# The inverse's diagonal blocks: block transposes on VectorE in place of transfers through memory, and new due times for the first stage

## The chip, the cores and the metric

One core of a Trainium2 chip. The metric is the device time of one execution in microseconds. Engines are called PE (TensorE), DVE (VectorE), ACT (ScalarE), POOL (GpSimd) and SP (SyncE, which here only issues transfers).

## The reference

Two layers on x of shape (2, 512, 256) in fp32. The change touches only the first part, a gated delta-rule attention (16 key heads, two value heads each, width 128):

```
q, k, v, z, b, a = projections of x;  q, k, v through a causal convolution of 4 taps, then SiLU
beta = sigmoid(b);  g = -exp(A_log) * softplus(a + dt_bias), summed along a chunk
M    = strictly lower part of (k*beta) k^T * exp(g_i - g_j)       per chunk
Tinv = (I + M)^-1                                                 per chunk
u = Tinv (v*beta);  w = Tinv (k*beta*exp(g));  then a scan over the chunks:
  v_new = u - w S;  o = (q*exp(g)) S + attn v_new;  S = S*exp(g_last) + kdecay^T v_new
out = rmsnorm(o * silu(z)) @ W_out
```

Behind it come a feed-forward with ternary weights, a second attention, a second feed-forward and a mixture of 8 experts, in later stages that this change leaves alone (two feed-forwards' weights are prepared in this stage, and the first feed-forward's products are its filler at the end).

## The kernel before

The kernel takes chunks of 128 tokens. A head pair k (one key head, two value heads, here called head) has 16 matrices of 128x128: CM[p, m, i], m = value head and token block, p the partition. Td holds the inverses of the diagonal 32x32 blocks: 4 blocks on the 4 quarters of the partitions, 16 matrices side by side, 512 elements a partition.

Stage one (`gdn`) runs 16 heads. Each engine has streams, one per kind of work and head (`v_key`, `v_query`, `v_value`, `v_inverse`, `v_recur`, `v_finish` on DVE, `pe_*` on PE, and so on). A stream yields a due time before each piece, and `in_order` (lines 85 to 98) merges the streams of an engine by due time, `TURN * k` plus the table's number (tables `FIRST` for head 0, `AT`, `FINAL` for head 15, `START` for what is done once; a piece whose due time lies before that of the piece ahead of it in its stream follows that one at once). The result is a fixed order of instructions on each engine; the times themselves do nothing, an instruction runs when its semaphores allow. The inverse of head k + 1 runs beside the recurrence of head k, whose steps are named with their index: S[i], og[i], R[i] on DVE; TR[i], AV[i], SU[i], KS[i] on PE; z projections zp, output transposes oTp, output products wout.

The inverse before, for head k:
- DVE multiplies the scores by the decay into CM (line 981).
- SP (`sp_blocks`, lines 503 to 525) writes the block columns of CM to memory (cm_d, two transfers) and reads the 16x16 diagonal blocks back, transposed so that one partition holds one block of one matrix: blk, 8 transfers of 16 KB.
- DVE substitutes (`v_inverse`, 18 steps, lines 1024 to 1031): 7 rows in pairs of product and sum for the two 8x8 halves, then 4 steps that join them to 16x16. Result tb, 128 blocks on 128 partitions.
- SP writes tb to memory (t_d, line 519), waits for it and for a memset of Td by POOL (`pool_inverse`, line 1139), and reads it back as diagonal 16x16 blocks of Td: 8 transfers (line 525).
- PE and the others grow the inverse from 16 to 32 (P16, line 597, which waits for Td; TU16), 64 (P32, TU32) and 128 (P64, PU64, U64b). DVE: U0 (transpose of Td into Ud), T16, U16, UBd, U32. Ud is a buffer of its own, blk one of 272 elements a partition.

Of the kernel before, what the change touches and what calls it, by code (L numbers as in the profile page):

```python
# [384 lines left out]
def gdn(nc, a, c, pair, bank, sb, dram, m):  # L385
# [117 lines left out]
    def sp_blocks(sp, k):  # L503
        yield at(k)["cm"]
        sp.wait_ge(*s["CM"](1, k))
        for half in halves:
            sp.dma_start(cm_d[half, :, :], CMf[half, :, half]).then_inc(s["cm_out"].sem, 16)
# [1652 lines left out]
```

## Time and profile before

| | us |
|---|---|
| median of 3 runs (lowest, highest) | 1553.54 (1552.95, 1556.1) |
| the profiled execution, span | 1551.7 |
| PE busy | 1401.1 |
| DVE busy | 1046.9 |
| ACT busy | 865.6 |
| POOL busy | 534.3 |
| middle: head 2's P16 to head 14's | 235.07 to 1043.93 |

The span is the time from the first to the last instruction of the one profiled execution, on its one core; its own time is not given apart from it. A matmul in fp32 appears as two records, so "x8" are four matmuls. Idle time of an engine stands with what ended it. "Clock" is the TensorE clock that was granted, as a share of 2.4 GHz.

### The profile page before, as it was taken

The numbers are of one execution on the slowest core, as the hardware profiler recorded it, in microseconds if no ns is written. First come the engines' busy times: TensorE is split into PE (matmuls) and PEld (weight loads), VectorE is DVE, ScalarE is ACT, GpSimd is POOL, SyncE is SP. The second block draws the span as 40 slices with busy tenths as digits, with TensorE's granted clock in tenths as the row PEclk, the third lists the DMA queues.
The fourth block names the chain that finished last, engine by engine and source line by source line (L and its number), as shares of the span: only waits on it lengthen the run. The fifth ranks groups of instructions, "written<-read, shape, count | busy, mean of one in ns | idle before, by whom it ended". The sixth has DMA issues, their size and how long they took to land. (4 is left out here: it accounts for less than half of the span.)

```text
span 1551.7 us, 35674 instructions
## 1 busy us (share of the span) xinstructions
PE 1401.1 (90%) x13996; PEld 1045.2 (67%) x13996; DVE 1046.9 (67%) x2132; ACT 865.6 (56%) x1740; POOL 534.3 (34%) x562
## 2 busy tenths in 40 slices
PE   4569999999999999999999999999899977998998
PEld 3335767777776777777677777777578754555855
DVE  4887686877868687786858778686735544773344
ACT  5555656666666665666666666666355316676210
POOL 1872332342323233233323323333335446541100
PEclk9678999999999999999999999999989988999999
DMA  5112020201202021020102102110311130002100
GB/s 168 37 49 59 9 39 16 67 22 20 41 14 38 16 67 29 13 46 21 27 16 66 29 13 45 23 25 21 91 36 44 41 89 1 1 1 52 31 14 14
DMA packets 142486, 56.39 MB, mean 36 GB/s; under 512 B 109776, under 2 KB 134992, under 8 KB 142064
## 3 DMA queue, kind: packets, MB, share of 16 engines
q1 hardware_dynamic: 133424, 48.20, 13.4%
q10 hardware_dynamic: 8896, 5.91, 1.2%
q8 instruction: 113, 1.85, 0.5%
q14 instruction: 53, 0.43, 0.1%
HBM read 37.11 MB, written 16.97 MB: 35 GB/s over the span
## 5 line engine op out<-in xcount | busy, mean ns | idle before, releaser
L1153 POOL TENSOR_TENSOR og<-og,sz 128x256 f32<-128x256 f32 x128 | 93.3, 729 | 518.8 <-DVE og L1096 300.9
L690 PE MATMUL banks<-wz,xT 128*128 128x256 f32 x512 | 129.2, 397 | 13.8 <-DVE yacc L1116 13.8
L943 DVE SCALAR_TENSOR_TENSOR Yv<-banks,cwall,Yv 128x511 f32<-128x511 f32 (+2 forms) x192 | 130.3, 740 | 7.5 <-ACT Yv L783 7.4
L542 PE MATMUL banks<-wv,xT 128*128 128x512 f32 x256 | 121.5, 619 | 11.1 <-DVE Yv L943 9.6
L761 PE MATMUL banks<-wo,oT 128*128 128x256 f32 x512 | 123.8, 385 | 0.0
L542 PE MATMUL banks<-wqk,xT 128*128 128x512 f32 x256 | 121.7, 610 | 0.2 <-DVE Yk L943 0.2
L690 PEld LDWEIGHTS banks<-wz,xT 128*128 128x128 f32 x512 | 96.3, 196 | 36.6 <-issue 23.9
L930 ACT ACTIVATE junk<-og 128x512 f32<-128x512 f32 x64 | 40.6, 634 | 121.1 <-POOL og L1153 121.1
L1160 POOL TENSOR_TENSOR rn<-ss,c_half 128x4 f32<-128x4 f32 x64 | 64.5, 1007 | 122.0 <-DVE ss L1110 122.0
L761 PEld LDWEIGHTS banks<-wo,oT 128*128 128x128 f32 x512 | 93.6, 192 | 11.9 <-issue 0.7
L734 PE MATMUL banks<-V,A 128*128 128x128 f32 x512 | 85.8, 290 | 9.1 <-ACT V L910 9.1
L542 PEld LDWEIGHTS banks<-wv,xT 128*128 128x128 f32 x256 | 48.1, 198 | 61.6 <-issue 61.5
L1882 DVE TENSOR_REDUCE mx<-banks 128x1 f32<-128x128 f32 (+3 forms) x128 | 57.4, 487 | 43.5 <-PE banks L1805 43.1
L1082 DVE TENSOR_TENSOR St<-Sd,banks 128x256 f32<-128x256 f32 x64 | 26.9, 420 | 84.6 <-PE banks L739 84.6
L1125 POOL TENSOR_TENSOR E<-E,nsk 128x1024 f32<-128x1024 f32 x32 | 60.0, 1897 | 68.8 <-DVE nsk L970 51.3
L1107 DVE TENSOR_REDUCE ss<-junk 128x4 f32<-128x512 f32 x64 | 43.8, 684 | 56.9 <-ACT junk L930 56.9
L734 PEld LDWEIGHTS banks<-V,A 128*128 128x128 f32 x512 | 69.3, 191 | 18.5 <-ACT V L910 14.0
L542 PEld LDWEIGHTS banks<-wqk,xT 128*128 128x128 f32 x256 | 48.5, 196 | 43.4 <-issue 41.9
L935 ACT ACTIVATE oT<-banks,nw 128x512 f32<-128x512 f32 x64 | 44.4, 694 | 58.9 <-PE banks L753 58.9
L910 ACT COPY V<-banks 128x256 f32<-128x256 f32 x128 | 47.8, 374 | 48.2 <-PE banks L721 48.1
L943 DVE SCALAR_TENSOR_TENSOR Yk<-banks,cwall,Yk 128x511 f32<-128x511 f32 (+2 forms) x96 | 64.5, 740 | 6.1 <-ACT Yk L783 6.1
L721 PEld LDWEIGHTS banks<-R,UB 128*128 128x128 f32 x384 | 55.5, 193 | 19.3 <-issue 12.0
(380 smaller groups left out, 3663.2 us busy)
## 6 DMA issues: line engine op xcount, KB each, us to landing
cm_d<-CM SPq DMA_DIRECT2D x32, 256.0 KB, 4.0
wqk<-in_L_attn_W_qkvz SPq DMA_DIRECT2D x8, 512.0 KB, 4.6
wv<-in_L_attn_W_qkvz SPq DMA_DIRECT2D x8, 512.0 KB, 4.2
wz<-in_L_attn_W_qkvz SPq DMA_DIRECT2D x16, 256.0 KB, 2.9
wo<-in_L_attn_W_out SPq DMA_DIRECT2D x16, 256.0 KB, 3.1
blk<-cm_d SPq DMA_DIRECT2D x128, 16.0 KB, 1.8
t_d<-tb SPq DMA_DIRECT2D x16, 128.0 KB, 1.7
Td<-t_d SPq DMA_DIRECT2D x128, 16.0 KB, 1.9
```

The source lines that it names most:

```text
L542: ins = pe.matmul(bank[b][:, :], xT[:, d, b * S + of_batch, :], w[:, d, :], start=(d == 0), stop=(d == KD - 1))
L690: ins = pe.matmul(bank[7][:, b * 256:(b + 1) * 256], xT[:, d, b * S + q, :], wz[:, d, :], start=(d == 0), stop=(d == KD - 1))
L721: ins = pe.matmul(pV[:, h * DH:(h + 1) * DH], UB[k % 2][:, h * NT + n, :], R[b][:, h, :] if q else vn[k % 2][:, n, h, :], start=True, stop ...
L734: ins = pe.matmul(pK[:, h * DH:(h + 1) * DH], A[k % 2][:, h, n, :], V0[b][:, h, :], start=True, stop=True)
L761: ins = pe.matmul(bank[7][:, b * D:(b + 1) * D], oT[:, b, h, :], wo[k % 2][:, h, :], start=(h == 0), stop=(h == VR - 1))
L910: act.copy(V0[b][:, :, :], bank[6][:, 0:256].rearrange("p (h d) -> p h d", h=VR)).then_inc(s["V0"].sem, 1)
L935: act.activation(oT[:, :, :, :], bank[7][:, :].rearrange("p (b h t) -> p b h t", b=B, h=VR), ACT.Copy, scale=m["nw"][:, 0:1]).then_inc(s[" ...
L943: v.scalar_tensor_tensor(y, bank[b][:, 0:T - j], conv_w(k, t)[:, 3 - j:4 - j], y, ALU.mult, ALU.add).then_inc(s["tap"].sem, 1)
L1125: pool.tensor_tensor(E[:, h, :, :], E[:, h, :, :], nsk[:, h, :].unsqueeze(2).to_broadcast([P, NT, P]), ALU.mult).then_inc(s["nE"].sem, 1)
L1153: pool.tensor_tensor(og[:, n, :, :], og[:, n, :, :], sz[q % 2][:, b, :].rearrange("p (h d) -> p h d", h=VR), ALU.mult).then_inc(s["osz"].s ...
L1160: pool.tensor_tensor(rn[:, q, :, :], ss[:, q, :, :], c["neghalf"][:, 0:B * VR].rearrange("p (b h) -> p b h", b=B), ALU.pow).then_inc(s["rn ...
L1882: v.tensor_reduce(x[:, t, g:g + 1], top[i % 2][:, 0:(t + 1) * P], AX, ALU.max).then_inc(s["mx"].sem, 1)
```

## The change

SP's stream `sp_blocks` and POOL's `pool_inverse` go, with the two buffers in memory. Five or six DVE instructions come in their place. Before the substitution: four transposes in 32x32 blocks, one for each quarter of the partitions, turn the four diagonal 32x32 blocks of the 16 matrices into blk (now 528 elements a partition), so that a partition stands for one of the two 16x16 halves of one matrix and holds its values from both halves of the block's other side, and one copy_predicated picks those on the diagonal (constant `odd`). After it: one product spreads tb to two halves, of which a constant (`own`, 1 or 0) keeps one, and one transpose writes Td whole, zeros included. Ud now lies in blk's memory, so blk(k) waits for the last readers of Ud(k-1). Three small instructions make the constants at the start.

```diff
+        pairs = blk[:, 0:512].rearrange("p (i b j) -> p i b j", b=2, j=16)
+        bu = blk[:, :].rearrange("p (u x) -> p u x", u=2)[:, :, 0:256].rearrange("p u (i j) -> p u j i", j=32)[:, :, 0:8, :]
-        bu, tu, b16, t16 = two(blk), two(tb), sixteen(blk), sixteen(tb)
+        tu, b16, t16 = two(tb), pairs[:, :, 0, :].rearrange("p i j -> p j i"), sixteen(tb)
+        apart = t512[:, :].rearrange("p (c b i) -> p c b i", b=2, i=16)
+        yield at(k)["blk"]
+        v.wait_ge(*s["CM"](1, k))
+        if k:
+            v.wait_ge(*s["TU32p"](0, k - 1))
+            v.wait_ge(*s["UBd"](0, k - 1))
+        for g in quarters:
+            ins = v.transpose(pairs[g, :, :, :].rearrange("p i b j -> p i (b j)"), CMf[g, :, g].rearrange("p m (b i) -> p i b m", b=2))
+        ins.then_inc(s["blk"].sem, 1)
+        v.wait_ge(*s["blk"](0, k))
+        v.copy_predicated(pairs[:, :, 0, :], c["odd"][:, :].unsqueeze(2).to_broadcast([P, 16, 16]), pairs[:, :, 1, :]).then_inc(s["blk"].sem, 1)
...
+        yield at(k)["base"]
+        v.tensor_tensor(apart, t16.rearrange("p i c -> p c i").unsqueeze(2).to_broadcast([P, 16, 2, 16]), c["own"][:, :].unsqueeze(1).unsqueeze(3).to_broadcast([P, 16, 2, 16]), ALU.mult).then_inc(s["wide"].sem, 1)
+        v.wait_ge(*s["wide"](0, k))
+        if k:
+            v.wait_ge(*s["Tf"](0, k - 1))
+        else:
+            v.wait_ge(*s["pact"](3))
+        v.transpose(Td[:, :, :].rearrange("p m (b c) -> p c b m", b=2), apart.rearrange("p c b i -> p c (b i)")).then_inc(s["base"].sem, 1)
         yield at(k)["U0"]
-        v.wait_ge(*s["base"](7, k))
+        v.wait_ge(*s["base"](0, k))
```

All numbers of `AT`, `FIRST`, `FINAL` and `START` are new; `TURN` (69.84) stays. A few of `AT`: wqk 137.01 to 77.24, P16 52.55 to 47.47, KS -180.04 to -2.13, pw1 to pw3 -356.83, 3.65, -120.68 to 42.83, 42.83, 44.5, w1 46.29 to 55.46, sub1 to sub3 -26.51, -98.52, -78.75 to 34.75, 43.12, 48.38, new blk 34.75 and base 50.78. Merged, they give these orders in a middle turn (k the head of the recurrence, j = k + 1 that of the inverse; read from AV[0] and og[0] on):

```
PE before   AV0 SU0 oTp3(k-1) pw0-3 TR1 wout3(k-1) E0 E1 AV1 SU1 KS2 E2 E3 zp1 TR2 AV2 SU2 KS3 oTp0 TR3 P16 P16x wout0 vT0 vT1 AV3 SU3 KS4 vT2 vT3 TU16
PE after    AV0 SU0 oTp3(k-1) pw0 TR1 wout3(k-1) E0 E1 AV1 SU1 KS2 E2 E3 pw1 pw2 TR2 pw3 zp1 AV2 SU2 KS3 P16 oTp0 P16x TR3 wout0 AV3 SU3 KS4 vT0 vT1 TU16
DVE before  og0 sub0-3 y3(k-1) S1 og1 R2 red0 w1 S2 og2 R3 w2 w3 U0 y0 S3 og3 R4 red1 T16 U16 UBd
DVE after   og0 blk sub0 sub1 S1 sub2 og1 R2 y3(k-1) red0 sub3 base S2 og2 R3 w1 w2 w3 U0 S3 og3 R4 y0 red1 T16
```

At the start, ACT's order was two casts (qc0, qc1) with an Abs and a Sign, xT, qc2 to qc5; it becomes qc0 to qc5, xT. DVE's k1 k2 k3, then quantisation with two comparisons, becomes k1 k2, quantisation with two comparisons, k3. In the last turn (head 15's inverse beside head 14's recurrence) the orders are

```
PE before   zp0 TR0 qT QK AV0 SU0 pv0-3 oTp3 TR1 wout3 AV1 SU1 KS2 zp1 TR2 AV2 SU2 KS3 oTp0 TR3 pw0-3 wout0 AV3 SU3 KS4 P16 P16x vT0-3 zp2 TU16 TR4 f0_0 P32
PE after    TR0 zp0 pv0-3 AV0 qT SU0 oTp3 TR1 wout3 AV1 SU1 KS2 QK TR2 zp1 AV2 pw0 pw1 SU2 KS3 oTp0 TR3 pw2 pw3 wout0 AV3 SU3 KS4 P16 P16x vT0-3 TR4 zp2 AV4 TU16 P32 f0_0
DVE before  AT0 AT1 sub0 sub1 S0 og0 sub2 sub3 y3 S1 og1 R2 red0 v1 S2 og2 R3 v2 v3 w1-3 U0
DVE after   blk sub0-2 S0 og0 v1-3 S1 og1 R2 y3 nq AT0 red0 sub3 S2 og2 R3 base AT1 w1-3
```

## Rows read from the trace of the kernel before

**Rows 1.** The page: busy us, share of the span and instructions.
```profile
PE 1401.1 (90%) x13996; PEld 1045.2 (67%) x13996; DVE 1046.9 (67%) x2132; ACT 865.6 (56%) x1740; POOL 534.3 (34%) x562
```
**Rows 2.** Windows: us, then busy PE, PEld, DVE, ACT, POOL; clock; DMA share.
```profile
0.00:102.19 102.19, 52.27 (x211) 33.42 (x211) 71.65 (x127) 51.82 (x79) 53.36 (x33) 0.78 0.30 86
235.07:1043.93 808.86, 774.39 (x8929) 596.77 (x8928) 609.81 (x1238) 509.89 (x1081) 265.22 (x289) 1.00 0.15 31
1043.93:1116.00 72.07, 63.97 (x720) 49.26 (x721) 50.37 (x100) 38.41 (x87) 26.18 (x26) 0.96 0.12 22
1116.00:1150.00 34.00, 30.62 (x538) 24.71 (x537) 14.89 (x28) 16.82 (x37) 6.39 (x6) 0.82 0.29 95
```
**Rows 3.** PE's groups, 235.07 to 1043.93: busy us, mean ns | idle before, releaser.
```profile
L690 PE MATMUL banks<-wz,xT 128*128 128x256 f32 x384 | 94.1, 388 | 7.4 <-DVE yacc L1116 7.4
L734 PE MATMUL banks<-V,A 128*128 128x128 f32 x384 | 64.5, 291 | 8.0 <-ACT V L910 8.0
L753 PE MATMUL banks<-c_ident,og 128*128 128x128 f32 x192 | 29.2, 275 | 5.3 <-ACT sz L886 5.3
L580 PE MATMUL banks<-Yq,Yk 128*128 128x128 f32 x192 | 24.6, 281 | 3.0 <-ACT sq L827 3.0
L597 PE MATMUL banks<-Td,CM 32*32 32x32 f32 x1536 | 16.4, 194 | 10.3 <-issue 6.6 <-DMA Td<-t_d 3.7
```
**Rows 4.** Timeline of PE: start us, us; oTp[0] (TR[3] follows), P16, vT0.
```profile
503.85 0.63 PE L753 MATMUL banks<-c_ident,og 128*128 128x128 f32 x4 [0.44 <-ACT sz L886]
...
504.94 1.07 PE L597 MATMUL banks<-Td,CM 32*32 32x32 f32 x103
...
509.93 1.04 PE L591 MATMUL banks<-c_ident,Yv 128*128 128x128 f32 x8
```
**Rows 5.** Timeline of DVE: v taps, og[0], sub first and last, S[1], R[2].
```profile
481.56 4.02 DVE L943 SCALAR_TENSOR_TENSOR Yv<-banks,cwall,Yv 128x511 f32<-128x511 f32 x6
...
489.49 0.41 DVE L1098 TENSOR_SCALAR og<-banks 128x256 f32<-128x256 f32 x1
490.43 0.29 DVE L1025 TENSOR_TENSOR t<-blk,tb 128x2 f32<-128x2 f32 x1 [0.53 <-DMA blk<-cm_d]
...
496.90 0.69 DVE L1031 TENSOR_REDUCE tb<-t 128x64 f32<-128x512 f32 x1
...
498.23 0.42 DVE L1086 COPY St<-banks 128x256 f32<-128x256 f32 x1
...
498.89 0.60 DVE L1075 SCALAR_TENSOR_TENSOR R<-banks,tab,vn 128x128 f32<-128x128 f32 x2
```
**Rows 6.** Timeline of SP's queue, the same turn.
```profile
499.34 3.75 SPq L525 DMA_DIRECT2D Td<-t_d  x8
```
**Rows 7.** DVE's groups by shape, whole span.
```profile
L1048 DVE COPY UB<-Ud 32x512 f32<-32x512 f32 x64 | 39.5, 617 | 1.2
L1057 DVE STREAM_TRANSPOSE UB<-banks 32x512 f32<-32x512 f32 x32 | 22.9, 714 | 37.5 <-ACT Tf L870 20.2 <-PE banks L647 17.3
L1028 DVE TENSOR_TENSOR t<-blk,tb 128x512 f32<-128x512 f32 x16 | 16.9, 1057 | 0.6
L1037 DVE COPY_PREDICATED Td<-c_lo,banks 128x512 f32<-128x512 int32 x16 | 11.6, 722 | 5.4 <-PE banks L597 5.4
L1586 DVE TENSOR_TENSOR qk<-qk,qk_parts 128x640 f32<-128x640 f32 x8 | 6.6, 854 | 2.2 <-ACT qk_parts L1618 2.2
```
**Rows 8.** Timelines of ACT and DVE in the start: casts, comparisons.
```profile
28.20 2.00 ACT L1180 CAST UB<-og 128x1024 bf16<-128x1024 f32 x2
...
52.42 5.86 DVE L1213 TENSOR_TENSOR vn<-vn,qthr 128x1024 bf16<-128x1024 bf16 x2
```
**Rows 9.** Timeline of PE in the last turn: zp1, pw0 to pw3, P16.
```profile
1104.17 3.62 PE L690 MATMUL banks<-wz,xT 128*128 128x256 f32 x8 [3.57 <-DVE yacc L1116]
...
1113.55 5.37 PE L542 MATMUL banks<-wv,xT 128*128 128x512 f32 x8 [1.35 <-DVE Yv L943]
...
1122.32 1.29 PE L597 MATMUL banks<-Td,CM 32*32 32x32 f32 x128
```

More of the change, by code:

```diff
@@ L139, in psum @@
     return [pair[i // 2][:, i % 2, :] for i in range(8)], pair
-PREP = {"px": -B, "pwba": -1, "psmall": -3, "pcw": -1, "cwp": 1, "cwe": 1, "iota": 2, "const": 15, "pln": 3 + NT, "prs": 1, "pxTp": NT, "pxT": NT, "pba": 1, "pgate": 9, "pact": 4, "pgsum": 1, "pgT": 1, "pgp": 5, "pg_d": -6}
+PREP = {"px": -B, "pwba": -1, "psmall": -3, "pcw": -1, "cwp": 1, "cwe": 1, "iota": 2, "const": 18, "pln": 3 + NT, "prs": 1, "pxTp": NT, "pxT": NT, "pba": 1, "pgate": 9, "pact": 4, "pgsum": 1, "pgT": 1, "pgp": 5, "pg_d": -6}
 def constants(nc):
@@ L152, in constants @@
     c["lo16"] = con("lo16", [P, C], I32)
+    c["odd"], c["own"] = con("odd", [P, 8], I32)[:, 0:1], con("own", [P, 8])[:, 0:2]
     c["neghalf"], c["poshalf"] = c["half"][:, 0:16], c["half"][:, 16:32]
@@ L203, in on_vector @@
         ch.step(v.tensor_scalar(t[4][:, :], col[:, :], 4, None, ALU.logical_shift_right))
+        ch.step(v.tensor_copy(c["odd"][:, :], t[3][:, 0:1]))
+        ch.step(v.tensor_copy(c["own"][:, 1:2], t[3][:, 0:1]))
+        ch.step(v.tensor_scalar(c["own"][:, 0:1], c["own"][:, 1:2], -1.0, 1.0, ALU.mult, ALU.add))
         for name in ("lo16",):
@@ L337 @@
 AT = {
[11 rows of a table removed]
[10 rows of a table added]
+    "wout1": 12.5, "y": 20.11, "RECUR": 92, "STEP": 8.67, "OUT": 19.14, "blk": 34.75,
 }
 FIRST = {
[11 rows of a table removed]
[10 rows of a table added]
+    "wout1": 16.13, "y": 20.2, "RECUR": 89.35, "STEP": 8.95, "OUT": 19.08, "blk": 40.52,
 }
 FINAL = {
[10 rows of a table removed]
-    "ogn": -264.95, "oTp": 1.55, "oT": 10.53, "wout0": 9.53, "wout1": -178.5, "y": 18.53, "RECUR": 95.11, "STEP": 8.31, "OUT": 20.41,
[10 rows of a table added]
+    "wout1": 13.62, "y": 22.49, "RECUR": 92.46, "STEP": 8.31, "OUT": 19.02, "blk": 32.3,
 }
 START = {
[5 rows of a table removed]
[5 rows of a table added]
 }
@@ L386, in gdn @@
     s = signals(nc, {
-        "wqk": -2, "wv": -1, "wz": -1, "wo": -1, "gl": -2, "cm_out": -2, "blk": -8, "tu_out": -1, "base": -8,
[1 row of a table added]
         "proj": 8, "Ep": 4, "kTp": 2, "KK": 2, "qTp": 2, "QK": 2, "vTp": 4, "P16p": 1, "T16p": 1, "P32p": 1, "TU32p": 1, "P64p": 2, "U64p": 2,
@@ L409, in gdn @@
     E, CM, A = sb("E", [P, VR, NT, P]), sb("CM", [P, VR, NT, P]), many("A", 2, [P, VR, NT, P])
-    Td, Ud, P2, Tf, P4 = (placed(n, [P, HC, w]) for n, w in (("Td", C), ("Ud", C), ("P2", C), ("Tf", 2 * C), ("P4", 2 * C)))
+    Td, P2, Tf, P4 = (placed(n, [P, HC, w]) for n, w in (("Td", C), ("P2", C), ("Tf", 2 * C), ("P4", 2 * C)))
+    blk = sb("blk", [P, 528])
+    Ud = blk[:, 0:HC * C].rearrange("p (m i) -> p m i", i=C)
     UB = many("UB", 2, [P, HC, P])
@@ L415, in gdn @@
     sk, nsk = sb("sk", [P, VR, NT]), sb("nsk", [P, VR, NT])
-    blk, tb = sb("blk", [P, 272]), sb("tb", [P, 272])
+    tb = sb("tb", [P, 272])
     t512, p8 = sb("t512", [P, 512]), sb("p8", [P, 8, 8])
@@ L422, in gdn @@
     oT = sb("oT", [P, B, VR, P])
-    cm_d, t_d = dram("cm_d", [P, HC, 2 * C]), dram("t_d", [P, 16, 16])
     Wq = a["L0_attn_W_qkvz"].rearrange("(k p) (h n) -> p k h n", p=P, n=QKVZ)
@@ L501, in sp_weights @@
         sp.dma_start(wo[k % 2][:, :, :], Wo[:, k, :, :]).then_inc(s["wo"].sem, 16)
[L503 to L507, printed above, removed]
-        sp.wait_ge(*s["cm_out"](1, k))
-        if k:
-            sp.wait_ge(*s["sub"](17, k - 1))
-        else:
-            sp.wait_ge(*s["zero"](2))
-        for q in range(8):
-            rows = slice(q * 16, (q + 1) * 16)
-            cols = slice(q % 4 * 16, (q % 4 + 1) * 16)
-            sp.dma_start(blk[rows, 0:256].rearrange("m (j i) -> m j i", i=16), cm_d[rows, :, cols].rearrange("j m i -> m j i")).then_inc(s["blk"].sem, 16)
-        yield at(k)["base"]
-        sp.wait_ge(*s["sub"](17, k))
-        sp.dma_start(t_d, tb[:, 0:256].rearrange("p (i c) -> p i c", c=16)).then_inc(s["tu_out"].sem, 16)
-        sp.wait_ge(*s["tu_out"](0, k))
-        sp.wait_ge(*s["TU0"](0, k))
-        for q in range(8):
-            rows = slice(q * 16, (q + 1) * 16)
-            cols = slice(q % 2 * 16, (q % 2 + 1) * 16)
-            sp.dma_start(Td[rows, :, cols], t_d[rows, :, :].rearrange("m i c -> i m c")).then_inc(s["base"].sem, 16)
     def pe_project(pe, k, t, name):
@@ L624, in pe_inverse @@
         yield at(k)["P16"]
-        pe.wait_ge(*s["base"](7, k))
+        pe.wait_ge(*s["base"](0, k))
         pe.wait_ge(*(s["Eexp"](3, k + 1) if k + 1 < HK else s["AT"](1, k)))
@@ L858, in act_inverse @@
         else:
-            act.wait_ge(*s["zero"](4))
+            act.wait_ge(*s["zero"](2))
         for g in range(2):
@@ L979, in v_key @@
                 v.wait_ge(*s["P64p"](1, k - 1))
-                v.wait_ge(*s["cm_out"](1, k - 1))
             v.tensor_tensor(CM[:, h, :, :], pair3, E[:, h, :, :], ALU.mult).then_inc(s["CM"].sem, 1)
@@ L1020, in v_inverse @@
             if i == 1:
-                v.wait_ge(*s["blk"](7, k))
-                if k:
-                    v.wait_ge(*s["tu_out"](0, k - 1))
+                v.wait_ge(*s["blk"](1, k))
             t3 = t512[:, 0:2 * i * i].rearrange("p (u c j) -> p u c j", u=2, c=i)
@@ L1045, in v_inverse @@
         else:
-            v.wait_ge(*s["zero"](4 + k))
+            v.wait_ge(*s["zero"](3 + k))
         for g in quarters:
@@ L1130, in pool_key @@
         pool.tensor_tensor(nrm[:, :], nk[:, :], c["poshalf"][:, 0:NT], ALU.pow).then_inc(s["nrm"].sem, 1)
-    def pool_inverse(pool, k):
-        yield at(k)["zero"]
-        if k:
-            pool.wait_ge(*s["TU32p"](0, k - 1))
-            pool.wait_ge(*s["UBd"](0, k - 1))
-        else:
-            pool.wait_ge(*s["pact"](3))
-        pool.memset(Td[:, :, :], 0.0).then_inc(s["TU0"].sem, 1)
     def pool_recur(pool, k):
@@ L1397, in act_forward @@
             if n == 0:
-                act.wait_ge(*s["sub"](17, LAST))
+                act.wait_ge(*s["base"](0, LAST))
             elif n == 8:
@@ L1440, in v_forward @@
                 v.wait_ge(*s["P64p"](1, LAST))
-                v.wait_ge(*s["cm_out"](1, LAST))
             elif n == 8:
@@ L1460, in on_sync @@
     def on_sync(sp):
-        streams(sp, (sp_rows, sp_weights, sp_blocks), (start["sp"], sp_ternary), (sp_forward, sp_second))
+        streams(sp, (sp_rows, sp_weights), (start["sp"], sp_ternary), (sp_forward, sp_second))
     def on_vector(v):
@@ L1471, in pool_fill @@
         yield START["fill2"]
-        pool.memset(blk[:, :], 0.0).then_inc(s["zero"].sem, 1)
         pool.memset(Tf[:, :, :], 0.0).then_inc(s["zero"].sem, 1)
@@ L1479, in on_gpsimd @@
     def on_gpsimd(pool):
-        streams(pool, (pool_key, pool_inverse, pool_recur, pool_finish), (start["pool"], pool_fill, pool_ternary), (pool_parts, pool_forward))
+        streams(pool, (pool_key, pool_recur, pool_finish), (start["pool"], pool_fill, pool_ternary), (pool_parts, pool_forward))
     def on_scalar(act):
```

81 rows, old and new, of tables (AT, ATTN, FINAL, FIRST) are left out of this document.

## The prediction

> **What bounds the kernel now.** I read the busy shares first. TensorE (PE) is busy 90% of the span, VectorE (DVE) 67%, GpSimd (POOL) 34% [rows 1]. The average hides three stretches, so I took busy time by window, cut at starts of P16 (the first one of the inverse that needs Td): the start to head 0's P16, twelve turns in the middle, and the two windows of the last turn [rows 2]. In the middle a turn is 808.86 / 12 = 67.4 us and PE is busy 774.4 of 808.9 us, so it idles 2.9 us a turn. At the start and in the last turn PE idles far more and its granted clock is below full (0.78 at the start, 0.96 and 0.82 in the last turn). The groups of PE's instructions then say who ends its idle time in the middle: 7.4 us yacc before zp, 8.0 V0 before AV, 5.3 sz before oTp, 3.0 the squares before QK, and 10.3 before P16 [rows 3]. Only the last belongs to the transfers that go: 3.7 us wait for Td from memory, 6.6 are gaps inside P16 that wait for nothing the profile shows. So 0.86 us a turn, 13 us in all: that is what is to be had directly in the middle.
>
> **Why so little: the round trip is off PE's path.** In the turn at 480 to 560 us, DVE ends the scores' last piece and og[0] at 489.9, starts the substitution at 490.4 and ends it at 497.6 [rows 5]. SP issues the eight Td transfers from 499.34 for 3.75 us [rows 6], and P16 starts at 504.94 [rows 4]. PE fills the time between with decays, z projections and the recurrence. The transfers cost latency, not an engine; their replacement costs DVE time, and DVE is in order: it carries the recurrence (S, R) as well.
>
> **Removed.** 32 + 128 + 16 + 128 DMA issues on SP, a POOL memset of Td a turn. Neither queue is anyone's bound; without them SP's loads of weights and of g only come earlier. I cost this at nothing in the middle.
>
> **Added on DVE, per head.** (a) Four transposes of 32x512. The same form from PSUM takes 714 ns [rows 7], and four on different partitions run one behind the other: 2.85. (b) copy_predicated over 256 elements: half of the 722 ns for 512, and a fixed part: 0.45. (c) One product of 512 elements with strided operands, 1.06 like L1028. (d) One transpose of 128x512, 0.71 by the 714. With the waits between, 5.1 us a head, of which 3.3 stand ahead of the substitution and 1.85 behind it. DVE has room as a total (609.8 of 808.9 us in the middle [rows 2]); the question is the order.
>
> **The middle, walked through.** By the new tables DVE does, after og[0] at 489.9: blk 3.35, sub0 and sub1, S[1], sub2, og[1], R[2], y, red, sub3, base, and only then S[2]. The substitution is 7.15 (490.43 to 497.59), S, og, R together 1.26 (498.23 to 499.49) [rows 5], y 0.6, red with its wait for the squares 1.1, base 1.85: Td is ready at 489.9 + 3.35 + 7.15 + 1.26 + 0.6 + 1.1 + 1.85 = 505.2. In the new PE order P16 stands ahead of oTp[0] and TR[3]; these two took 504.94 - 503.85 = 1.1 us [rows 4], so today's P16 start of 504.94 answers to 503.85 in the new order. The chain is 1.35 us later, but the 0.86 us of wait and gap that today follow are covered by the new wait: +0.5. Second, S[2] and R[3] are late behind base, so the w taps (w1 to w3, now all behind R[3]; six took 4.0 in the rows of v) end at about 510.8 and their SiLU at 511.5. PE reaches vT0, today at 509.93 [rows 4, 5], at about 511.0, with oTp, TR, AV, SU and KS now ahead of it and the gap inside P16 gone: +0.5. On the other side the wait of zp (0.6 a turn) goes, because zp[1] now stands behind R[2]; but TR[2] waits there for R[2] about as long. Whatever is behind (T16, U16, TU32, P64) is 1 to 2 us earlier than now and PE never waited for it. Sum +0.9 (rounded from +1.0 with small waits at AV that fall away) a turn; 13 turns between head 1's and head 14's P16: +12. Bounds: if the four transposes run at the 617 ns of the 32x512 copies [rows 7], -0.4 a turn; if the SiLU is just in time, another -0.5: 0. Upward see rival C.
>
> Is a rule against it? The transposes of (a) read the scores with 512 bytes from element to element, (d) writes with 128 bytes. What the trace shows: a product of two SBUF operands with 32 or 64 bytes between elements takes 1057 ns for 512 elements, one of 640 packed elements 854, that is 683 for 512: 1.55 times as long [rows 7]. No row has a transpose with such a stride. The Trainium skill (Advanced Engine Details and Errata, SBUF Cachelines) says the same in general: accesses that each fall on another 16-byte line pay a penalty. By another page of it (Vector Engine (DVE) Microarchitecture Reference, The reshape front-end and per-opcode configuration) the transpose keeps one element per cycle and lane; that is the form that the 714 ns show. I take 714 as the nearest row and keep the stride as rival C.
>
> **The start.** Up to head 0's P16 (102.19) PE is busy 52 of 102 us and DVE 72 [rows 2]; from 41 us on DVE is nearly full, so its order decides. Gain: P16.0 need no longer wait for two round trips. But AT stands ahead of the substitution in both orders, and it, not blk, was late; behind the substitution today come v taps, quantisation and w taps before U0 anyway. Loss: the new ACT order puts all six casts ahead of the xT copies that feed the first projections; four casts of 1.0 us [rows 8] that had come behind them now come ahead, and their input lands late. Then k3 stands behind two comparisons that took 5.9 us [rows 8]; what follows from k3 (SiLU, transposes, nk) loses its cover. And 5 us of new DVE work on a full DVE. Against this, q taps fill a wait for POOL. Sum +3, bounds -1 (all of it under the slow POOL chain) and +9.
>
> **The last turn.** Here PE has too little to fill with. It waits 3.57 for yacc before zp at 1104, because y and og stand behind the whole substitution, and 1.35 before pw at 1113.55, which then takes 5.37 us in a window whose clock is 0.96 on the mean, with falls to half in it [rows 2, 9]; P16 runs at 1122.32. In the new order S[0] comes behind sub2, v taps before S[1], QK is held back as filler, pw0 and pw1 come right behind AV[2], and Td needs no memset and no memory. Walking both engines from AV[7] of head 13 with the same durations I get P16 of head 15 at about 1115 and the transposes of v about 7 us earlier; then P32 to U64b with one filler (f0_0) and less half clock, 2 more: -9. Bounds -3 (the filler order only) to -14.
>
> **Sum.** Middle +12, start +3, end -9: +6 on the profiled span of 1551.7 (the page gives no other time of that execution) is 1557.4. The median shown, 1553.54, is 1.8 above the span, which I add: 1559.
>
> **Rivals.**
> B, the waits go and nothing comes in their place: if base is done 1.5 us sooner than I reckon, P16 finds Td and TR[2] finds R[2]; then PE loses neither the 0.86 before P16 nor the 0.6 of zp. For it speaks that both sit on one DVE chain, so one shorter step gives both back, and that the new order was free to choose where P16 stands; against it, that my sum of rows leaves base 1.3 us late. It decides below 2 us for blk. 13 x 1.48 = -19, end -9, start +3: 1551.7 - 25 + 1.8 = 1528.
> C, the strides: 1.55 times for the five transposes is 5 x 0.39 = 2.0 us a turn more on the chain on which PE waits, 13 x 2.0 = +26: 1585. It decides wherever a transpose costs over 0.9. This is the side of slower; its mechanism is one, the read pattern, its place the two chains before and behind the substitution. It is what the skill's line rule would make of this kernel.
> D, nothing: in the middle P16's wait only changes its name (DVE for DMA), and start and end cancel (+4, -4): 1553.5. For it speaks PE at 96% of the middle; against it the long idle times of the last turn, which are easily had.
>
> **How the numbers follow.** Forecast 0.42, B 0.29, C 0.12, D 0.17. What a measurement of this kernel can tell from no change is about 0.2%, 3.1 us. The forecast's own range is 1549 to 1569; of its 0.42, 0.28 lie above 1556.6, 0.07 within and 0.07 below 1550.4. Slower: 0.28 + 0.12 + 0.03 of D = 0.43. Faster: 0.29 + 0.07 + 0.03 of D = 0.39. Same: 0.07 + 0.11 = 0.18. The range reaches to B and to C: 1529 to 1583.
>
> **What would show it.** In the trace after, by steps: the transposes of blk (714 ns each, or 1.1 us: C); in the middle, what ends PE's idle before P16 (DVE, 1 to 2.5 us a turn: the forecast; 0: B), before TR[2] (R) and before the transposes of v (ACT); DVE busy a turn from 50.8 to 56; the turn at 68.3 (B: 65.9, C: 70.3); head 0's P16 at 105; the stretch from head 14's P16 to the end 9 us shorter. The forecast is wrong if the turn is shorter than 67.4, that is if DVE's chain was not what P16 waited for, or if the start costs or gives more than 9.

## The result, and the profile after

Measured: 1587.41 us median (1582.63 to 1590.07) against 1553.24 (1552.79 to 1556.1), 1.0216 times as long, interval 1.0196 to 1.0237. The prediction was 1559 (1529 to 1583): slower was right, the size was not, and the time lies outside the range. The profiled execution took 1586.14 us, its span is 1584.4; all sums below are made against spans, 1584.4 - 1551.7 = +32.7.

The page of the kernel after, then windows of it, with the columns of [rows 2]. The first three answer to the first three there; the last two are neighbouring turns:

```profile
PE 1400.0 (88%) x13996; PEld 1038.5 (66%) x13996; DVE 1125.5 (71%) x2247; ACT 857.9 (54%) x1738; POOL 549.0 (35%) x545
```
```profile
0.00:100.33 100.33, 47.02 (x195) 30.81 (x195) 65.98 (x126) 47.85 (x74) 49.73 (x30) 0.81 0.24 78
242.63:1084.13 841.50, 784.02 (x8928) 596.03 (x8929) 671.90 (x1321) 506.03 (x1080) 275.88 (x276) 0.99 0.06 17
1084.13:1157.82 73.69, 67.91 (x751) 53.27 (x751) 59.82 (x119) 39.27 (x90) 30.01 (x28) 0.98 0.17 51
...
384.27:453.65 69.38, 64.41 (x744) 48.93 (x744) 55.98 (x111) 42.30 (x90) 23.13 (x23) 1.00 0.06 17
453.65:523.93 70.28, 65.91 (x744) 50.19 (x744) 56.15 (x111) 42.09 (x90) 21.52 (x23) 0.98 0.03 9
```

The middle has 841.50 / 12 = 70.1 us a turn, 67.4 before. PE idles 57.5 us in the twelve turns, 34.5 before: 4.8 a turn against 2.9. Its busy time rose as well, from 64.5 to 65.3 a turn. Who ends PE's idle time now, against [rows 3] (PE's groups of the middle):

```profile
L700 PE MATMUL banks<-R,UB 128*128 128x128 f32 x288 | 53.0, 310 | 10.1 <-DVE R L1072 10.0
L576 PE MATMUL banks<-Td,CM 32*32 32x32 f32 x1536 | 19.2, 200 | 31.4 <-DVE Td L1028 31.4
L550 PE MATMUL banks<-c_ident,Yq 128*128 128x128 f32 x96 | 15.1, 279 | 15.6 <-ACT Yq L767 15.6
```

The waits before zp, AV, oTp and QK are gone. In their place P16 waits 2.6 us a turn for Td from DVE, TR[2] 0.8 for R, and the transposes of q 1.3 for their SiLU. The prices stand in DVE's groups by shape, against [rows 7]:

```profile
L1002 DVE STREAM_TRANSPOSE blk<-CM 32x512 f32<-32x512 f32 x64 | 67.3, 1052 | 0.7
L1028 DVE STREAM_TRANSPOSE Td<-t 128x512 f32<-128x512 f32 x16 | 16.8, 1052 | 0.6
L1022 DVE TENSOR_TENSOR t<-tb,c_own 128x512 f32<-128x512 f32 x16 | 16.4, 1025 | 0.5
L1031 DVE STREAM_TRANSPOSE blk<-Td 128x512 f32<-128x512 f32 x16 | 11.3, 705 | 0.0
L1005 DVE COPY_PREDICATED blk<-c_odd,blk 128x256 f32<-128x256 int32 x16 | 7.1, 442 | 0.6
```

The five transposes with a stride (elements that do not lie side by side) take 1052 ns each, the packed one of the same length 705. I had entered 714 for all.

DVE's timeline in the turn read shows the new stretch, from og[0] to blk, and from the substitution's last sum to Td; PE's timeline beside it ends with P16, to be read against [rows 4]:

```profile
506.84 0.41 DVE L1095 TENSOR_SCALAR og<-banks 128x256 f32<-128x256 f32 x1
507.17 4.24 DVE L1002 STREAM_TRANSPOSE blk<-CM 32x512 f32<-32x512 f32 x4
511.44 0.45 DVE L1005 COPY_PREDICATED blk<-c_odd,blk 128x256 f32<-128x256 int32 x1
...
520.25 0.69 DVE L1020 TENSOR_REDUCE tb<-t 128x64 f32<-128x512 f32 x1
...
521.77 1.01 DVE L1022 TENSOR_TENSOR t<-tb,c_own 128x512 f32<-128x512 f32 x1
522.82 1.06 DVE L1028 STREAM_TRANSPOSE Td<-t 128x512 f32<-128x512 f32 x1
523.73 0.41 DVE L1079 TENSOR_TENSOR St<-Sd,banks 128x256 f32<-128x256 f32 x1
```
```profile
516.67 0.71 PE L700 MATMUL banks<-R,UB 128*128 128x128 f32 x4 [0.86 <-DVE R L1072]
...
521.12 0.59 PE L682 MATMUL banks<-St,Yq 128*128 128x256 f32 x2
523.93 0.75 PE L576 MATMUL banks<-Td,CM 32*32 32x32 f32 x64 [2.22 <-DVE Td L1028]
```

A second, smaller thing is in the two neighbouring turns above: one of them has a granted clock of 0.98 and 1.5 us more of PE time. Windows around the P16 that starts at 453.65, after 2.69 us of idle, show where:

```profile
453.65:455.15 1.50, 1.50 (x95) 1.29 (x99) 1.50 (x5) 0.12 (x1) 0.90 (x2) 1.00 0.00 0
455.15:458.15 3.00, 3.00 (x69) 2.67 (x56) 3.00 (x6) 2.17 (x7) 2.00 (x2) 0.50 0.02 5
```

The clock is granted at half (1.2 GHz) for some 3 us shortly behind the idle time, beginning within the small matmuls of P16. In the middle seven of twelve turns have it, in the kernel before one. That is where PE's 0.8 us more of busy time a turn come from, as far as these windows show.

### The profile page after: what moved, and what is told of

Its sections match the earlier page's. It is cut to its first block and busy times, and to the rows that moved or that the text cites. A ratio compares the mean times of both kernels' runs of the same rounds, so it can differ in the third digit from the quotient of the medians.

```text
span 1584.4 us, 35419 instructions
## 1 busy us (share of the span) xinstructions
PE 1400.0 (88%) x13996; PEld 1038.5 (66%) x13996; DVE 1125.5 (71%) x2247; ACT 857.9 (54%) x1738; POOL 549.0 (35%) x545
## 5 line engine op out<-in xcount | busy, mean ns | idle before, releaser
L521 PE MATMUL banks<-wqk,xT 128*128 128x512 f32 x256 | 127.5, 623 | 6.0 <-DVE Yk L922 6.0
L1149 POOL TENSOR_TENSOR rn<-ss,c_half 128x4 f32<-128x4 f32 x64 | 75.3, 1177 | 162.3 <-DVE ss L1107 162.3
L740 PE MATMUL banks<-wo,oT 128*128 128x256 f32 x512 | 128.6, 397 | 0.0
L669 PE MATMUL banks<-wz,xT 128*128 128x256 f32 x512 | 121.3, 380 | 1.5 <-DVE yacc L1113 1.5
L740 PEld LDWEIGHTS banks<-wo,oT 128*128 128x128 f32 x512 | 99.4, 202 | 18.5 <-issue 6.2
L881 ACT ACTIVATE QS<-banks,tab 128x128 f32<-128x128 f32 x192 | 60.0, 368 | 48.4 <-DVE R L1072 47.7
L914 ACT ACTIVATE oT<-banks,nw 128x512 f32<-128x512 f32 x64 | 44.5, 695 | 75.9 <-PE banks L732 75.7
L713 PE MATMUL banks<-V,A 128*128 128x128 f32 x512 | 82.6, 284 | 2.1 <-ACT V L889 2.0
L700 PE MATMUL banks<-R,UB 128*128 128x128 f32 x384 | 68.5, 303 | 13.6 <-DVE R L1072 13.4
L713 PEld LDWEIGHTS banks<-V,A 128*128 128x128 f32 x512 | 73.1, 192 | 10.2 <-ACT V L889 2.7
L1153 POOL TENSOR_TENSOR og<-og,rn 128x512 f32<-128x512 f32 x64 | 76.5, 1195 | 4.9
```

What stands on the lines that cost most here:

```text
L521: ins = pe.matmul(bank[b][:, :], xT[:, d, b * S + of_batch, :], w[:, d, :], start=(d == 0), stop=(d == KD - 1))
L669: ins = pe.matmul(bank[7][:, b * 256:(b + 1) * 256], xT[:, d, b * S + q, :], wz[:, d, :], start=(d == 0), stop=(d == KD - 1))
L700: ins = pe.matmul(pV[:, h * DH:(h + 1) * DH], UB[k % 2][:, h * NT + n, :], R[b][:, h, :] if q else vn[k % 2][:, n, h, :], start=True, stop ...
L713: ins = pe.matmul(pK[:, h * DH:(h + 1) * DH], A[k % 2][:, h, n, :], V0[b][:, h, :], start=True, stop=True)
L740: ins = pe.matmul(bank[7][:, b * D:(b + 1) * D], oT[:, b, h, :], wo[k % 2][:, h, :], start=(h == 0), stop=(h == VR - 1))
L881: ins = act.activation(QS[b][:, h, :], bank[4 + b][:, 256 + h * DH:256 + (h + 1) * DH], ACT.Copy, scale=tab[:, k, EG, h, n:n + 1])
```

## Experiments

"Middle" is the mean of twelve turns, from head 2's P16 to head 14's; the kernel before has 67.4, the changed kernel 70.1. Ratios are against the kernel before, timed beside each run (medians 1551.73, 1549.17, 1552.89). Windows and turns come from one profiled execution of each kernel.

A turn is PE's busy time plus its idle time, so the runs told below can be laid side by side. All in us a turn, in the middle; the last column is the time at half clock.

| kernel | turn | PE busy | PE idle | half clock |
|---|---|---|---|---|
| before | 67.4 | 64.5 | 2.9 | 0.3 |
| changed | 70.1 | 65.3 | 4.8 | 2.0 |
| without strides | 68.2 | 64.8 | 3.4 | 1.7 |
| transposes, old order | 74.8 | 66.8 | 8.0 | 9.1 |
| transfers, new order | 74.0 | 66.0 | 8.0 | 7.2 |
| P16 and base later | 69.7 | 65.2 | 4.5 | 0.9 |
| both moves | 69.1 | 65.6 | 3.5 | 3.1 |
| POOL's packing | 67.8 | 64.9 | 2.9 | 1.4 |
| packing and both moves | 66.0 | 64.6 | 1.4 | 0.9 |

**The stride taken away.** The transposes read and write packed elements; nothing else differs.

```diff
-            ins = v.transpose(pairs[g, ...], CMf[g, :, g].rearrange("p m (b i) -> p i b m", b=2))
+            ins = v.transpose(pairs[g, ...], CMf[g, :, :].rearrange("p m x -> p (m x)")[:, 0:512].rearrange("p (i b m) -> p i b m", b=2, m=16))
-        v.transpose(Td[:, :, :].rearrange("p m (b c) -> p c b m", b=2), ...)
+        v.transpose(Td[:, :, :].rearrange("p m x -> p (m x)").rearrange("p (c b m) -> p c b m", b=2, m=16), ...)
```

> The five block transposes per head read and write the same number of elements, but side by side: the four of blk read 512 packed elements of CM, the one of Td writes packed. The values are therefore no longer the inverse's; only the access pattern of five instructions a head differs from the changed kernel. Theory S (the stride is the price): each falls from 1052 to about 710 ns, DVE's chain is 1.7 us a turn shorter, the wait before P16 falls from 2.6 to about 0.9 us, the turn from 70.1 to 68.4 us, the time from 1587 to 1587 - 13 x 1.7 = 1565 us. Rival T (the order costs it, not the price): the instructions get shorter but PE then waits for R or V instead, the turn stays above 69.5 and the time above 1580. Rival U (32x512 transposes are slow for another reason, e.g. reading SBUF where the 714 ns read a PSUM bank): they stay at 1050 and the time at 1587.

Measured: 1554.79 us, 1.0027 (1.0010 to 1.0044), span 1556.2, middle 68.2. DVE's groups of the whole span, then the middle's window and PE's waits in it:

```profile
L1002 DVE STREAM_TRANSPOSE blk<-CM 32x512 f32<-32x512 f32 x64 | 44.8, 700 | 0.7
...
L1028 DVE STREAM_TRANSPOSE Td<-t 128x512 f32<-128x512 f32 x16 | 11.4, 711 | 0.5
```
```profile
239.40:1057.60 818.20, 777.90 (x8928) 595.14 (x8928) 651.58 (x1321) 506.23 (x1080) 275.82 (x276) 0.99 0.06 17
```
```profile
PE banks L576 <- DVE Td L1028: 24.3, 12, 2.4
PE banks L550 <- ACT Yq L767: 15.6, 12, 1.3
```

352 and 341 ns a piece are gone, and with them 28.2 us of span: nearly all that the change had lost. Theory S holds and took more than its 22 us. Its second half does not: P16 still waits 24.3 / 12 = 2.0 us. The 1.9 us that the turn lost came off three places: 0.6 at P16, 0.8 at TR[2], whose wait for R is gone, and 0.5 of PE's busy time (784.02 to 777.90). So a shorter DVE chain gives back its time wherever PE waited for it, not at the one wait that I had watched.

**The price by itself.** A stretch of its own behind stage one, one line for each pattern; S elements of 4 bytes from one to the next:

```diff
+    for _ in range(4):
+        ch.step(v.transpose(mo[:, 0:512].rearrange("p (a b) -> p a b", b=32), mi[:, 0:512 * S].rearrange("p (a b s) -> p a b s", s=S, b=32)[:, :, :, 0]))
```

> The changed kernel with a stretch of its own behind stage one, in which DVE runs block transposes and copies of 512 fp32 elements a partition, four times each and one behind the other, with 4, 8, 16, 32, 64 and 128 bytes from element to element on the reading side, and the same on the writing side. Theory S (a stride costs a transpose as it costs a product): packed 0.70 us, from some stride on 1.05 us on either side, copies as well. Open: where it begins (8, 16 or 32 bytes), whether both sides together cost twice, and whether 512 bytes cost more than 32.

With the added stretch the kernel took 1701.05 us (one execution); only the rows of the stretch are read. No other engine runs beside it. The groups; in order: transposes that read with 4, 8, 16, 128 bytes from element to element, that write with 8, 16, 128, that read and write with 32; copies that read with 8, 16, 128; the changed kernel's read of 32 partitions by itself.

```profile
L109 DVE STREAM_TRANSPOSE mo<-mi 128x512 f32<-128x512 f32 x4 | 2.8, 711 | 0.1
L111 DVE STREAM_TRANSPOSE mo<-mi 128x512 f32<-128x512 f32 x4 | 2.8, 712 | 0.1
L113 DVE STREAM_TRANSPOSE mo<-mi 128x512 f32<-128x512 f32 x4 | 4.3, 1078 | 0.1
L119 DVE STREAM_TRANSPOSE mo<-mi 128x512 f32<-128x512 f32 x4 | 4.2, 1043 | 0.1
L121 DVE STREAM_TRANSPOSE mo<-mi 128x512 f32<-128x512 f32 x4 | 2.9, 712 | 0.1
L123 DVE STREAM_TRANSPOSE mo<-mi 128x512 f32<-128x512 f32 x4 | 4.3, 1078 | 0.1
L129 DVE STREAM_TRANSPOSE mo<-mi 128x512 f32<-128x512 f32 x4 | 4.2, 1040 | 0.1
L131 DVE STREAM_TRANSPOSE mo<-mi 128x512 f32<-128x512 f32 x4 | 4.5, 1118 | 0.1
L135 DVE COPY mo<-mi 128x512 f32<-128x512 f32 x4 | 1.7, 428 | 0.1
L137 DVE COPY mo<-mi 128x512 f32<-128x512 f32 x4 | 2.5, 616 | 0.1
L141 DVE COPY mo<-mi 128x512 f32<-128x512 f32 x4 | 2.6, 638 | 0.1
L147 DVE STREAM_TRANSPOSE mo<-mi 32x512 f32<-32x512 f32 x4 | 4.1, 1032 | 0.1
```

It is a step: nothing at 8 bytes, 1.5 times from 16 on, either side, 128 bytes no more than 16, both sides hardly more than one (1118; at 32 bytes reading alone takes 1092, writing alone 1099). Packed, a transpose that reads SBUF takes 711 where the row of 714 reads PSUM, so the memory it reads from is not the cause. Nor is work of other engines beside it, since here there is none. The Trainium skill (Advanced Engine Details and Errata, SBUF Cachelines) says that a line of 16 bytes needs at least two accesses for full speed; these rows agree, since at 8 bytes two fp32 share a line and at 16 none do.

**Order against mechanism.** First the transposes in the old order, then the transfers in the new one.

```diff
-AT, FIRST, FINAL, START: the changed kernel's numbers
+AT, FIRST, FINAL, START: the numbers before, "blk" as "sub0", "base" right behind sub3
```

> The transposes with all due times of the kernel before; blk stands right ahead of the substitution, base right behind it (both behind og[0], ahead of y3 and S1). Theory S: Td is ready at og[0] + 4.7 + 7.2 + 2.1, about 1 us before the place where PE reaches P16, so PE no longer waits for Td; but S[1] and R[2] come 6.8 us later than in the kernel before, and TR[2] waits for R[2] some 4 us: turn 71 us, time 1553 + 13 x 3.5 + small = about 1600. Rival T (the new order is what costs, the transposes are cheap): the turn is 67.4 or less and the time 1555 or less. A result between, 1575 to 1590, says that order and price share it.

Measured: 1658.27 us, 1.0696 (1.0651 to 1.0741), middle 74.8. The waits of PE in the middle:

```profile
PE banks L669 <- DVE yacc L1113: 77.5, 13, 6.5
```

Slower than I had said by 58 us: not TR[2] but zp waits, for y3, which stands behind the whole block of transposes and substitution. Of the 7.4 us a turn against the kernel before, idle time is 5.1 and PE's busy time 2.3; the clock's mean in the middle is 0.94 here against 1.00. This is one place for the transposes in the old order; others were not tried.

```diff
-the numbers before
+the changed kernel's; SP's pieces and the memset of Td keep theirs (memset of the last head at 30)
```

> The kernel before, transfers through memory and all, with the new due times of every engine's pieces; only SP's own queue (g, weights, the block transfers) and the memset of Td keep places that the transfers need. Theory C (one chain, two prices): in the new order the substitution ends late, and a round trip of 7.3 us (end of the substitution to P16 in the kernel before) takes the place of transposes that cost 4.7 + 2.1 us: turn about 70, time about 1585, as slow as the changed kernel. Rival R (the new order alone is the gain of the change and the transposes alone are its loss): turn 67 or less, last turn 7 us shorter, time 1545 or less.

Measured: 1661.03 us, 1.0691 (1.0659 to 1.0722), middle 74.0.

```profile
PE banks L597 <- DMA Td<-t_d: 86.4, 13, 7.4
```
```profile
DVE t L1025 <- DMA blk<-cm_d: 14.9, 12, 2.4
```

Again slower than said, by 76. The turn is 4 us over my 70. I had left out the first round trip, for which DVE now waits too, but that is 14.9 / 12 = 1.2 of them; the rest was not taken apart (PE's busy time is 0.7 above the changed kernel's, at a clock of 0.95 on the mean). Neither rival of the two runs holds. The new order alone and the transposes alone, in the place tried, each cost over 100 us, both together 34: the two orders here are each fitted to one mechanism, and neither run gives the value of a part of the change. Part of their price is the clock.

**P16 and base later.**

```diff
-    "P16": 47.47, "P16x": 50.52, "base": 50.78
+    "P16": 53.85, "P16x": 53.85, "base": 52.2
```

> Three due times of the changed kernel: P16 and P16x behind wout0 (before: behind KS[3]), base on DVE behind R[3] (before: ahead of S[2]). Nothing is removed. Theory S (a DVE chain that is 2.6 us too long for its place): S[2] to R[3] run first, TR[3] finds R[3] after 0.7 us, P16 comes 3.5 us later on PE and 1.3 us later on DVE and no longer waits; turn 68.3 instead of 70.1, time 1587 - 13 x 1.9 = 1562. Rival V (DVE is the bound of the whole loop, the wait only moves): the wait turns up before TR[3], the transposes of v or TU16 and the time stays within 6 us of 1587.

Measured: 1578.43 us, 1.0176 (1.0129 to 1.0223), middle 69.7. PE's waits:

```profile
PE banks L550 <- ACT Yq L767: 15.6, 12, 1.3
PE banks L732 <- ACT sz L865: 11.2, 10, 1.1
PE banks L700 <- DVE R L1072: 9.9, 12, 1.0
PE banks L570 <- ACT Yv L767: 8.8, 10, 0.9
PE banks L732 <- POOL og L1153: 6.3, 2, 3.2
```

P16's wait (31.4) is gone, and three others have taken most of it: oTp for sz and for og, and the transposes of v; those for Yq and R are as they were. Nearer to V than to S. With P16's wait gone, the clock falls in two turns instead of seven.

**Single moves.** Two pieces between nk and Td: the SiLU of q earlier on ACT, and the norm of q (a stream of its own now) behind U0 on DVE.

```diff
-    "qs": 29.28
+    "qs": 29.0
```

> One due time of the changed kernel: the SiLU of q (ACT) ahead of the first tap of v, so that PE's transposes of q no longer wait for it (1.3 us a turn in the changed kernel). Theory L (the turn is a loop that closes through DVE: PE from P16 to the transposes of k, the squares on ACT, then DVE without a gap from nk to Td, then P16; what PE waits for between nk and Td is slack): the 1.3 us vanish before qT and turn up before P16, turn 70.1, time within 4 us of 1587. Rival P (PE's waits add up): turn 68.8, time 1587 - 14 x 1.3 = 1569.

Measured: 1583.04 us, 1.0208 (1.0180 to 1.0236), middle 70.1. The turn is as theory L says, the place is not: the wait for Yq is gone and P16 still waits 31.4 us for Td, no more; the time turns up before TR, which waits 22.6 for S and R (10.0 in the changed kernel).

```diff
-    "nq": 32.41
+    "nq": 58
```

> The changed kernel with the norm of q (two sums of squares and one small instruction, 1.65 us on DVE between nk and Td) moved behind U0. No instruction is added or removed, no transpose touched. Theory L (see the run beside it): the gapless stretch from nk to Td is 1.65 us shorter and so is the turn, 68.4 to 68.6, time 1587 - 13 x 1.6 = 1566, although PE never waited for nq. Rival P: nothing but a later nq, 1587.

Measured: 1589.26 us, 1.0247 (1.0221 to 1.0274), middle 70.1. Theory L, as I had put it, fails: 1.65 us less between nk and Td and the turn no shorter. Two rows say where a part of it went, DVE's group of AT and PE's wait before it:

```profile
L972 DVE TENSOR_TENSOR A<-banks,E 128x1024 f32<-128x1024 f32 x24 | 28.3, 1220 | 6.2 <-PE banks L559 6.2
```
```profile
PE banks L550 <- ACT Yq L767: 15.6, 12, 1.3
```

DVE now waits 0.5 us a turn for QK, which is late because the transposes of q wait for their SiLU: the two are parallel branches. The window of the middle has a clock of 0.98 besides, 0.99 in the changed kernel, and PE is busy 0.4 us a turn longer. That is 0.9 of the 1.65; the rest was not taken apart. So the stretch is a mesh, not one chain.

**Both moves**, with sub2 ahead of S[1], and in the last turn sub0 to sub2 behind S[0] and og[0].

```diff
-AT: "qs": 29.28, "nq": 32.41, "sub2": 43.12; FINAL: "sub0", "sub1", "sub2": 32.3
+AT: "qs": 29.0, "nq": 58, "sub2": 42.5; FINAL: "sub0", "sub1", "sub2": 34.8
```

> The run of 1527 us without its gather: the four strided transposes for every head, but the norm of q behind U0, the SiLU of q ahead of v's first tap, sub2 ahead of S[1] and the last turn's order. Theory S (the four strided transposes are the bigger part): 3.5 us more on DVE between nk and Td, turn 68.6, time 1565. Rival O (the order was the trouble): 1545 or less. From the single moves (SiLU -4, norm 0 measured) I expect each to give little alone and 1.5 us a turn together, since one held the other: without the SiLU's move QK came late and DVE waited 0.5 us for it as soon as the norm was out of the way.

Measured: 1568.31 us, 1.0094 (1.0064 to 1.0123), middle 69.1. 19 us less than the changed kernel, where the two single moves gave nothing that can be told. sub2's place and the last turn's order were not run by themselves, so the 19 us cannot be split; the forecast of 1565 for this run was 3 us off. The kernel with POOL's packing and the same moves, further below, is 36 to 41 us shorter again: the four transposes are the bigger part.

**Packed by POOL.** The changed kernel, without the moves.

```diff
+    def pool_diag(pool, k):
+        yield at(k)["diag"]
+        pool.wait_ge(*s["CM"](1, k))
...
+        for n, g in enumerate(quarters):
+            pool.tensor_copy(diag[g, :].rearrange("p (i b m) -> p i b m", b=2, m=16), CMf[g, :, g].rearrange("p m (b i) -> p i b m", b=2)).then_inc(s["diag"].sem, 1)
+            pool.wait_ge(*s["diag"](n, k))
...
-        for g in quarters:
-            ins = v.transpose(pairs[g, ...], CMf[g, :, g]...)
+        v.transpose(pairs..., diag[:, :].rearrange("p (i b m) -> p i b m", b=2, m=16)).then_inc(s["blk"].sem, 1)
```

> POOL, which idles from about 501 to 507 and from 508 to 516 us in the turn read, copies the four diagonal 32x32 blocks of the 16 matrices into a buffer with packed rows right behind CM (four copies of 32x512, one behind the other), and DVE turns them with one packed transpose of 128x512 in place of the four strided ones. Theory S: DVE's part ahead of the substitution falls from 4.24 to 0.71 us; with 3.5 us less on the chain both P16's wait for Td (2.6 a turn) and TR[2]'s for R[2] (0.84) go: 1587 - 13 x 3.2 = about 1545, which is below the kernel before. POOL's four copies at about 1 us each end before DVE gets there. Rival T: waits move elsewhere and the time stays above 1575. Rival W: POOL's copies take over 2 us each (strided reads), blk waits for them and delays POOL's og product; the time rises over 1590.

Measured: 1566.21 us, 1.0093 (1.0062 to 1.0125), middle 67.8. A turn is 2.3 us shorter (3.2 expected). The wait of TR[2] for R is gone, P16 still waits 20.0 / 12 = 1.7 us a turn:

```profile
PE banks L576 <- DVE Td L1026: 20.0, 12, 2.7
```

Head 0's P16 comes at 110.5 instead of 100.3 and the last turn takes 79.3 instead of 73.7: DVE waits for POOL's copies there, 19.7 us for head 0 and 6.6 for head 15. Hence the next run.

**All together**: both moves, POOL's packing for heads 1 to 14 only.

```diff
     def pool_diag(pool, k):
+        if not 0 < k < LAST:
+            return
...
+        if 0 < k < LAST:
+            v.transpose(pairs..., diag...)
+        else:
             for g in quarters:
```

> POOL packs the diagonal blocks for heads 1 to 14 (head 0 and 15 keep the four strided transposes), sub2 ahead of S[1], the norm of q behind U0, the SiLU of q ahead of v's first tap, and in the last turn the first rows of the substitution behind S[0] and og[0]. Theory L: the stretch from nk to Td is 3.5 + 1.2 + 1.6 = 6.3 us shorter than in the changed kernel, so PE is the bound: 65.3 us busy a turn, turn 65.5 to 66.3; start as in the changed kernel, last turn 2 us shorter: 1587 - 13 x 4.2 - 2 = about 1530, below the kernel before (1552). Rival: another wait (sq, og, vT) of 1 us and more keeps the turn at 67 and the time at 1545.

Measured: 1527.4 us, 0.9862 (0.9835 to 0.9889), middle 66.0: 1.4% shorter than the kernel before, with 1 outside the interval, and shorter than the changed kernel. PE's waits in the middle, and POOL's copies:

```profile
PE banks L576 <- DVE Td L1033: 17.7, 11, 1.6
```
```profile
L1141 POOL COPY diag<-CM 32x512 f32<-32x512 f32 x56 | 60.6, 1083 | 6.9 <-DVE CM L959 4.3
```

Against the run with both moves alone, POOL's packing is worth 36 (by the ratios) to 41 us (by the medians), for 14 heads that save 3.5 us of DVE each.

**The start.** xT ahead of the casts in the changed kernel; then this and k3 ahead of the comparisons in the kernel of 1527 us.

```diff
-START: "xT": -48.29
+START: "xT": -70
```
```diff
-FIRST: "k3": 26.25
+FIRST: "k3": 13.69
```

> One due time of the changed kernel: ACT copies the transposes of x out (xT) ahead of the casts. Theory X (the four casts moved ahead of xT are the start's cost): PE no longer waits 4.9 us at 23.8, the first projection starts at 29 instead of 33.4 us, head 1's P16 comes 3 to 5 us earlier, time 1583. Rival Q (the start hangs on POOL's and DVE's quantisation): the projection is earlier and head 1's P16 is not; 1587.

Measured: 1583.16 us, 1.0189 (1.0160 to 1.0218); head 1's P16 at 170.7 instead of 172.7. PE's 4.9 us before xT are gone, and 4.6 appear a little later, before a product of the gates that waits for ACT; by 41 us the two traces are level.

> The run of 1527 us with xT ahead of the casts and k3 ahead of the two comparisons at the start. If both starts' costs are real and independent of the middle: head 1's P16 at 160 to 162 instead of 166, time 1522. Rival: the start hangs on the quantisation, 1527.

Measured: 1528.67 us, 0.9839 (0.9813 to 0.9864); head 1's P16 at 165.3 instead of 166.1. No gain that can be told: the start does not hang on these two orders. The rival named the quantisation; no run shows that.

## Why the prediction was wrong

The run without strides is what the prediction had in mind, transposes at 0.71 us and the new order. By the starts of P16 (us of span, one execution each; before: head 1 at 167.7, head 14 at 1043.9, end 1551.7):

| stretch | predicted | without strides | changed kernel |
|---|---|---|---|
| start to head 1's P16 | +3 | 169.9: +2.2 | 172.7: +5.0 |
| head 1's to head 14's, 13 turns | +12 | 1057.6: +11.5 | 1084.1: +35.2 |
| head 14's to the end | -9 | 1556.2: -9.2 | 1584.4: -7.5 |
| sum | +6 | +4.5 | +32.7 |

**The step that failed** is the price of the transposes: "I take 714 as the nearest row and keep the stride as rival C". The mechanism forecast, a longer DVE chain for which PE waits, is the one that the trace shows; the size of one of its terms was wrong: the transposes take 1.05 us, not 0.71. That is 5 x 0.34 us a head, and it carried the whole miss: without it 28 of the 33 us are gone. Rival C had it nearly to the number (5 x 0.39, turn 70.3, 1585) with a chance of 0.12. The choice was wrong by its own evidence: [rows 7] had a product at 1.55 times its packed price with a stride, and no row of a strided transpose at full speed. The 714 ns were read for their operation, and the pattern of the operands is what set the price. The range ended at 1583 because C was held for unlikely. The lower bound of the middle used 617 ns as the price of a packed copy; it is a mean of two kinds, and a packed copy takes 0.42 (428 in the stretch by itself).

**The middle's walk** (+0.9 a turn) comes out with packed transposes: 68.2, I had 68.3. Within it, P16's wait by DVE is as forecast (2.0, I had 1 to 2.5). The rest agrees in part by luck: TR[2] does not wait for R there, where I had 0.6, and the SiLU that I had late before the transposes of v (0.5) is late before those of q (1.3 us), which I had not seen. How much a strided turn costs was 1.8 us for 1.7 of instructions. Part of a turn's price is the clock: a turn with a fall costs 1.5 us of PE time more, and of twelve turns seven have one in the changed kernel and six without the strides, where P16 waits 2 us or more, three in the kernel of 1527 us, where it waits 1.6, two where it does not wait at all; no term stood for that.

**DVE's load.** DVE's busy time a turn is 671.90 / 12 = 56.0, the number forecast, but only because two errors cancel: the strides add 1.7, and 1.6 of other work is gone. Of that 1.6, 0.64 is in the copies UB<-Ud; the rest was not taken apart. The mean of 617 ns in [rows 7] hides two kinds: 47 of the 64 take 0.42 us, and the 17 that ran while a POOL product was under way take 0.77 to 2.25, one of them in each middle turn (1.05 to 1.07, beside a POOL product of 1.04). In the new order three of 64 are slow. No strided transpose took over 1079 ns, whether POOL was at work beside it or not.

**The start** is +2.2 without strides (I had +3), but not by the cause that I gave first: putting xT ahead of the casts gave 2 us of the 5 at the most. Head 0's P16 was not at 105 but at 100.3, earlier than before, so the step that I had reckoned as the loss did not happen; that +2.2 lies near +3 is luck. The loss is behind it. From head 0's P16 to head 1's takes 65.5 us before and 72.4 in the changed kernel. Neither POOL's packing alone (70.9) nor the moves alone (71.7) take it back, both together do (67.1, in two kernels). That points to DVE's chain for head 1, the same one as in the middle; no run shows it by itself. The kernels with four strided transposes and this start order spread from 70.8 to 74.6 here, so the strides' share (70.5 without them) cannot be told.

**The last turn**, with what follows it, is 7.5 us shorter with the strides, as forecast within 2. From head 14's P16 to head 15's it is 4.7 shorter (73.7, before 78.4), where I had 7; the rest comes later. Head 15's P16 is at 1157.82, and zp[1] waits 1.49 where [rows 9] have 3.57. From head 14's P16 to the end the transposes in the old order take 509.5 us, the transfers in the new order 511.9, the kernel before 507.7 and the changed kernel 500.3: here too neither part gives the gain alone. Which of the new places gives it was not tried.

**Rival B** (1528) needed blk under 2 us. With POOL's packing alone blk is 0.70 + 0.5, and B fails: the turn is 67.8, not 65.9, P16 still waits 1.7 and the time is 1566. The kernel of 1527 us has a turn of 66.0, near B's number, but it has the moves as well, and P16 still waits 1.6 there. **Rival D** falls with the sum.

## What to carry to other kernels

Read the access pattern before the operation: on DVE the bytes from element to element set the price of a transpose and of a copy (16 or more against 8 or less), and [rows 7] suggest the same of a product. A gather on an idle engine (here POOL, 4.3 us for 3.5 saved on DVE) can buy it back, where that engine is idle in time. Where an engine's wait is the place at which another engine's chain arrives, shortening the waiting engine gives nothing, and one branch of the other may hold the next; try such moves together. A new mechanism may need a new order and the order the mechanism: in the forms tried here each alone cost about three times what both cost. A mean over a group can hide two prices; look at the shortest and the longest before using it as one.
